# The last count and the mask of batch 1 taken from ScalarE's Sign pass, with all engine sequences in a new order

**Trace summary.** The page is one execution under the profiler, slowest core; times in us unless marked ns, Lnnn a source line. Parts: engine busy times, 40 slices in busy tenths (PEclk is TensorE's granted clock), DMA queues, the critical chain, the costliest instruction groups (busy, mean ns, idle before and its releaser), DMA issues.

```text
span 269.8 us, 3680 instructions
## 1 busy us (share of the span) xinstructions
PE 215.5 (80%) x947; PEld 105.0 (39%) x958; DVE 215.6 (80%) x379; ACT 192.0 (71%) x325; POOL 171.2 (63%) x324
## 2 busy tenths in 40 slices
PE   7744501503986896799999999999999999999985
PEld 7212101402733352343445444444544444444432
DVE  0368987998879998997999899897988787488381
ACT  2488995999999999998988967663619185241420
POOL 2045798885886868788977778886661823408330
PEclk9965755565799999999999999999999999999999
DMA  4999999979849478364104044306096115190675
GB/s 129 392 348 386 388 327 188 420 187 214 151 81 161 78 88 157 69 117 90 31 1 79 2 78 88 88 0 101 10 244 140 39 36 140 19 197 12 125 201 206
DMA packets 78998, 39.18 MB, mean 145 GB/s; under 512 B 67968, under 2 KB 70272, under 8 KB 78464
## 3 DMA queue, kind: packets, MB, share of 16 engines
q1 hardware_dynamic: 78976, 38.94, 58.6%
HBM read 17.96 MB, written 4.19 MB: 82 GB/s over the span
## 4 chain that ended last, share of the span: by engine, by line
PE 31%; ACT 20%; issue 15%; DVE 15%; POOLq 6%; POOL 6%; DMA 4%; DVEq 3%; ACTq 0%
PE U L394 10%; PE DN L413 10%; PE G L380 9%; ACT junk_c L491 6%; ACT S L540 5%; DVE S L741 4%; DMA S<-S 3%; ACT WdT L533 3%; DVE amh L746 2%; DVE m L607 2%; ACT sg L516 2%; ACT junk_x L505 1%; PE TR L413 1%; POOLq L911 1%; POOL X L935 1%
## 5 line engine op out<-in xcount | busy, mean ns | idle before, releaser
L380 PE MATMUL G<-WgT,xqT 128*128 128x512 bf16 x256 | 60.5, 379 | 4.7 <-ACT sg L516 4.6
L516 ACT ACTIVATE sg<-G,gsc 128x1024 f32<-128x1024 f32 x32 | 35.6, 1112 | 40.2 <-PE G L380 36.1
L394 PE MATMUL U<-WuT,xqT 128*128 128x512 bf16 x256 | 60.5, 379 | 1.7 <-DVE S L741 1.2
L491 ACT ACTIVATE junk_c<-rows,srch 128x512 int8<-128x512 f32 (+1 forms) x72 | 51.1, 716 | 5.0 <-POOL srch L904 3.3
L741 DVE TENSOR_TENSOR S<-U,sg 128x1024 f32<-128x1024 f32 x32 | 39.0, 1218 | 14.2 <-PE U L394 11.6
L1000 POOL TENSOR_SCALAR S<-S,qh 128x2048 int16<-128x2048 f32 x15 | 31.1, 2076 | 24.7 <-DVE qh L790 23.0
L413 PE MATMUL DN<-WdT,S 128*128 128x512 bf16 x198 | 45.7, 379 | 0.5
L380 PEld LDWEIGHTS G<-WgT,xqT 128*128 128x128 bf16 x256 | 24.5, 98 | 36.4 <-issue 5.5
L394 PEld LDWEIGHTS U<-WuT,xqT 128*128 128x128 bf16 x256 | 24.5, 98 | 33.7 <-DVE S L741 5.0
L746 DVE TENSOR_REDUCE amh<-S 128x1 f32<-128x2048 f32 x15 | 34.0, 2270 | 0.1
L524 ACT ACTIVATE junk_h<-S 128x2048 int8<-128x2048 f32 x16 | 30.5, 1903 | 3.7 <-DVE S L741 3.6
(11 more groups left out here) (144 smaller groups left out, 376.8 us busy)
## 6 DMA issues: line engine op xcount, KB each, us to landing
S<-in_L_ffn_w_gate SPq DMA_DIRECT2D x4, 1024.0 KB, 9.2
X<-in_x SPq DMA_DIRECT2D x4, 1024.0 KB, 10.5
S<-in_L_ffn_w_up SPq DMA_DIRECT2D x4, 1024.0 KB, 14.7
S<-in_L_ffn_w_down SPq DMA_DIRECT2D x4, 1024.0 KB, 6.4
out<-X SPq DMA_DIRECT2D x16, 256.0 KB, 2.8
C<-in_ctx SPq DMA_DIRECT2D x2, 256.0 KB, 6.7
C<-in_ctx SPq DMA_DIRECT2D x1, 512.0 KB, 11.0
S<-S SPq DMA_TRANSPOSE x17, 4.3
```

What stands on the lines that cost most here:

```text
L380: last = nc.tensor.matmul(G[:, c * 512:(c + 1) * 512], xqT[:, t, k, :], WgT[:, 4 * n:4 * n + 4, k, :], start=(k == 0), stop=(k == KD - 1))
L394: last = nc.tensor.matmul(U[:, c * 512:(c + 1) * 512], xqT[:, t, k, :], WuT[:, 4 * n:4 * n + 4, k, :], start=(k == 0), stop=(k == KD - 1))
L491: A(junk_c[:, j, :].bitcast(U8) if r == ROUNDS else junk_c[:, j, :], ROWS[a % 2][:, j, :], ACT.Sign, bias=nthr[:, j:j + 1], accum_out=cs[: ...
L516: A(sg[:, u % 2, :], G[:, :], ACT.Silu, scale=gsc[:, b % 2, t:t + 1]).then_inc(silu_done, 1)
```

**Starting point.**

| | before |
|---|---|
| median of 3 runs | 272.76 us |
| profiled execution | 272.7 us |
| its span | 269.8 us |
| TensorE busy (matmul) | 215.5 us, 80% |
| VectorE busy | 215.6 us, 80% |
| ScalarE busy | 192.0 us, 71% |
| GpSimd busy | 171.2 us, 63% |
| chain that ended last | PE 31%, ACT 20%, issue 15%, DVE 15% |

**Reference program.**

```
x   : 4 x 512 x 512, ctx : 4 x 512 x 128, w_gate, w_up : 2048 x 512, w_down : 512 x 2048
sim  = (ctx Wq^T)(ctx Wk^T)^T / (sqrt(32) * 4)             per batch, 512 x 512
thr  = k-th largest of each row of sim, k = int(0.3 * 512) = 153
A    = sigmoid(sim) * (sim >= thr);   A = (A + A^T) / 2
x    = x + (1 - g) * layernorm(x) + g * A                  g = sigmoid(gamma_raw)
y    = layernorm(x)
x    = x + bitlinear(silu(bitlinear(y, w_gate)) * bitlinear(y, w_up), w_down)
bitlinear(v, w): v by rmsnorm, quantised per row to 8 bits; w quantised to -1, 0, 1 by its mean |w|
```

**Modification.** Batch 1 joins `ACT_LAST`: ScalarE makes a fifth round of four Sign passes in batch 1, and VectorE's ranking there uses `rank_signs`, which has no count pass of its own. All engine sequences are given in a new order. The functions stay as they are. Cut to the parts that are spoken of:

```diff
-    ACT_LAST = (2, 3)
+    ACT_LAST = (1, 2, 3)
...
 # SyncE
-            w_load(0, w_gate, 0); w_load(0, w_gate, 1); w_load(0, w_gate, 2); c_load(0, 1, 2); c_load(1, 2, 4)
-            w_load(0, w_gate, 3); x_load(0); x_load(1); w_load(1, w_up, 0); w_load(1, w_up, 1); w_load(1, w_up, 2)
...
+            w_load(0, w_gate, 0); w_load(0, w_gate, 1); w_load(0, w_gate, 2); w_load(0, w_gate, 3)
+            w_load(1, w_up, 0); c_load(0, 1, 2); c_load(1, 2, 4); x_load(0); w_load(1, w_up, 1)
...
 # ScalarE
-            evac_hT(0); evac_GT(0); w_abs(0, 1); sims(0, 0); sims(0, 1); sims(0, 2); sims(0, 3); evac_hT(1)
-            counts(0, 0, 0); counts(0, 0, 1); counts(0, 1, 0); counts(0, 1, 1); counts(0, 2, 0); evac_GT(1)
-            counts(0, 2, 1); sims(1, 0); counts(0, 3, 0); counts(0, 3, 1); tanhs(0, 0); tanhs(0, 1); sims(1, 1)
-            w_abs(1, 0); w_abs(1, 1); sims(1, 2); sims(1, 3); tanhs(0, 2); w_abs(1, 2); tanhs(0, 3); w_abs(1, 3)
-            counts(1, 0, 0); counts(1, 0, 1); counts(1, 1, 0); w_round(1, 0); counts(1, 1, 1); counts(1, 2, 0)
-            w_round(1, 1); w_round(1, 2); counts(1, 2, 1); counts(1, 3, 0); centre(0, 0); x_squares(0, 0)
-            centre(0, 1); x_squares(0, 1); centre(0, 2); x_squares(0, 2); centre(0, 3); x_squares(0, 3)
-            evac_hT(2); counts(1, 3, 1); tanhs(1, 0); tanhs(1, 1); tanhs(1, 2); evac_GT(2); w_abs(2, 3)
-            w_abs(2, 0); w_round(1, 3); w_abs(2, 1); sims(2, 0); w_abs(2, 2); sims(2, 1); tanhs(1, 3); silu(0)
...
+            evac_hT(0); evac_GT(0); sims(0, 0); sims(0, 1); sims(0, 2); sims(0, 3); w_abs(0, 1); counts(0, 0, 0)
+            counts(0, 0, 1); counts(0, 1, 0); counts(0, 1, 1); evac_hT(1); counts(0, 2, 0); counts(0, 2, 1)
+            counts(0, 3, 0); counts(0, 3, 1); evac_GT(1); w_abs(1, 0); w_abs(1, 1); w_abs(1, 2); w_abs(1, 3)
+            sims(1, 0); sims(1, 1); sims(1, 2); tanhs(0, 0); sims(1, 3); tanhs(0, 1); tanhs(0, 2); tanhs(0, 3)
+            w_round(1, 0); w_round(1, 1); counts(1, 0, 0); counts(1, 0, 1); w_round(1, 2); counts(1, 1, 0)
+            counts(1, 1, 1); w_round(1, 3); counts(1, 2, 0); counts(1, 2, 1); centre(0, 0); x_squares(0, 0)
+            centre(0, 1); x_squares(0, 1); centre(0, 2); x_squares(0, 2); counts(1, 3, 0); evac_hT(2)
+            centre(0, 3); x_squares(0, 3); counts(1, 3, 1); evac_GT(2); counts(1, 4, 0); counts(1, 4, 1)
+            tanhs(1, 0); w_abs(2, 3); w_abs(2, 0); tanhs(1, 1); sims(2, 0); w_abs(2, 1); tanhs(1, 2); silu(0)
...
 # VectorE
-            w_scale(0); w_quant(0, 0); w_quant(0, 1); w_quant(0, 2); x_stats(0, 2, 3); rank(0, 0); rank(0, 1)
-            rank(0, 2); rank(0, 3); sim_stats(1, 0, 1); sim_stats(1, 2, 3); note_misses(0); threshold(0)
-            general_path(0); w_scale(1); masked(0, 0); masked(0, 1); masked(0, 2); masked(0, 3); x_stats(1, 0, 1)
...
+            w_quant(0, 0); x_stats(0, 0, 1); x_stats(0, 2, 3); w_quant(0, 1); rank(0, 0); rank(0, 1); rank(0, 2)
+            w_scale(1); rank(0, 3); sim_stats(1, 0, 1); sim_stats(1, 2, 3); note_misses(0); threshold(0)
+            general_path(0); masked(0, 0); masked(0, 1); masked(0, 2); w_quant(0, 2); w_quant(0, 3); masked(0, 3)
...
```

More of the change, by code:

```diff
@@ L440, in _ @@
[L440 to L449, removed]
@@ L450, in _ @@
[L450 to L452 removed]
+            a_transposes(0, 1); a_transposes(0, 2); a_transposes(0, 3); pre(2); pre_g(2); sims(2, 0); warm(8, 0)
+            warm(8, 1); gate(0); up(0); miss_total(1); sims(2, 1); gate(1); w_total(2); sims(2, 2); sims(2, 3)
@@ new lines, in _ @@
+            a_transposes(1, 0); up(1); a_transposes(1, 1); gate(2); a_transposes(1, 2); a_transposes(1, 3); up(2)
+            gate(3); up(3); pre(3); gate(4); up(4); gate(5); up(5); down(0, 0); gate(6); up(6); down(0, 1)
+            gate(7); up(7); pre_g(3); gate(8); sims(3, 0); miss_total(2); sims(3, 1); up(8); sims(3, 2); gate(9)
+            down(1, 0); down(1, 1); sims(3, 3); up(9); gate(10); up(10); gate(11); up(11); a_transposes(2, 0)
+            a_transposes(2, 1); a_transposes(2, 2); down(2, 0); down(2, 1); gate(12); up(12); a_transposes(2, 3)
@@ new lines, in _ @@
+            gate(13); up(13); down(3, 0); down(3, 1); gate(14); up(14); down(4, 0); down(4, 1); gate(15); up(15)
+            down(5, 0); down(5, 1); gate(16); up(16); gate(17); up(17); gate(18); up(18); gate(19); miss_total(3)
+            down(6, 0); up(19); down(6, 1); gate(20); up(20); down(7, 0); down(7, 1); gate(21); a_transposes(3, 0)
+            a_transposes(3, 1); up(21); a_transposes(3, 2); a_transposes(3, 3); gate(22); up(22); down(8, 0)
+            down(8, 1); gate(23); up(23); down(9, 0); gate(24); up(24); gate(25); up(25); down(9, 1); gate(26)
@@ L454, in _ @@
+            up(26); gate(27); up(27); gate(28); up(28); gate(29); down(10, 0); down(10, 1); gate(30); up(29)
+            gate(31); down(11, 0); down(11, 1); up(30); down(12, 0); down(12, 1); up(31); down(13, 0); down(13, 1)
+            down(14, 0); down(14, 1); down(15, 0); down(15, 1)
         @block.scalar
@@ L560, in _ @@
[L560 to L574, removed]
@@ new lines, in _ @@
+            w_round(2, 2); w_round(2, 3); centre(1, 0); silu(2); squares(0); counts(2, 0, 0); counts(2, 0, 1)
+            silu(3); centre(1, 1); counts(2, 1, 0); counts(2, 1, 1); silu(4); counts(2, 2, 0); x_squares(1, 0)
+            counts(2, 2, 1); x_squares(1, 1); centre(1, 2); centre(1, 3); silu(5); counts(2, 3, 0); squares(1)
+            silu(6); counts(2, 3, 1); counts(2, 4, 0); evac_hT(3); counts(2, 4, 1); silu(7); x_squares(1, 2)
+            x_squares(1, 3); evac_GT(3); sims(3, 0); sims(3, 1); silu(8); tanhs(2, 0); tanhs(2, 1); tanhs(2, 2)
@@ new lines, in _ @@
+            squares(2); sims(3, 2); squares(3); silu(9); tanhs(2, 3); sims(3, 3); counts(3, 0, 0); silu(10)
+            silu(11); squares(4); squares(5); centre(2, 0); counts(3, 0, 1); counts(3, 1, 0); silu(12)
+            centre(2, 1); counts(3, 1, 1); counts(3, 2, 0); silu(13); x_squares(2, 0); x_squares(2, 1)
+            centre(2, 2); counts(3, 2, 1); counts(3, 3, 0); counts(3, 3, 1); centre(2, 3); x_squares(2, 2)
+            silu(14); counts(3, 4, 0); counts(3, 4, 1); silu(15); x_squares(2, 3); squares(6); squares(7)
@@ L577, in _ @@
+            silu(16); silu(17); tanhs(3, 0); silu(18); silu(19); squares(8); tanhs(3, 1); tanhs(3, 2); tanhs(3, 3)
+            silu(20); silu(21); squares(9); centre(3, 0); centre(3, 1); x_squares(3, 0); x_squares(3, 1)
+            centre(3, 2); centre(3, 3); x_squares(3, 2); x_squares(3, 3); silu(22); silu(23); squares(10)
+            silu(24); silu(25); squares(11); silu(26); silu(27); silu(28); squares(12); squares(13); silu(29)
+            silu(30); silu(31); squares(14); squares(15)
         @block.vector
@@ L837, in _ @@
[L837 to L841, removed]
@@ new lines, in _ @@
+            x_stats(1, 0, 1); x_stats(1, 2, 3); x1(0, 0); x1(0, 1); w_quant(1, 0); x1(0, 2); x1(0, 3)
+            x_absmax(0, 0); x_scale(0, 0); x_absmax(0, 1); x_scale(0, 1); w_quant(1, 1); x_absmax(0, 2)
+            x_scale(0, 2); x_absmax(0, 3); x_scale(0, 3); x_cast(0, 0); rank(1, 0); rank(1, 1); rank(1, 2)
+            rank(1, 3); w_quant(1, 2); w_quant(1, 3); note_misses(1); threshold(1); x_cast(0, 1); general_path(1)
+            masked(1, 0); x_cast(0, 2); x_cast(0, 3); masked(1, 1); masked(1, 2); w_scale(2); masked(1, 3); mul(0)
@@ new lines, in _ @@
+            rank(2, 3); note_misses(2); mul(7); threshold(2); sim_stats(3, 0, 1); final(0); h_absmax(3)
+            h_scale(3); h_cast(2); mul(8); general_path(2); masked(2, 0); masked(2, 1); sim_stats(3, 2, 3); mul(9)
+            final(1); masked(2, 2); masked(2, 3); mul(10); h_absmax(4); h_floor(1); mul(11); x1(2, 0); x1(2, 1)
+            h_cast(3); h_scale(4); h_absmax(5); h_scale(5); x_stats(3, 0, 1); x1(2, 2); mul(12); x1(2, 3)
+            final(2); h_cast(4); mul(13); h_cast(5); x_stats(3, 2, 3); final(3); h_absmax(6); x_absmax(2, 0)
@@ new lines, in _ @@
+            x_absmax(2, 1); x_absmax(2, 2); x_absmax(2, 3); x_scale(2, 0, 1, 2, 3); mul(14); rank(3, 0)
+            h_scale(6); final(4); x_cast(2, 0, 1); x_cast(2, 2, 3); rank(3, 1); mul(15); rank(3, 2); h_absmax(7)
+            h_scale(7); mul(16); h_cast(6); rank(3, 3); mul(17); final(5); note_misses(3); h_absmax(8); mul(18)
+            h_cast(7); threshold(3); general_path(3); mul(19); h_floor(2); masked(3, 0); final(6); masked(3, 1)
+            masked(3, 2); h_scale(8); h_absmax(9); masked(3, 3); mul(20); final(7); h_cast(8); x1(3, 0); x1(3, 1)
```

97 lines of the change are left out of this document (43 added, 54 removed).

**Forecast.** ScalarE was taken to set the pace from about 47 us until TensorE is fully fed. Up to 5.4 us of filled waits against 2.8 us added gave at most 2.6 us, counted as 1.7: 271.1 us, range 268.3 to 274.6.

**After the run.** Run time went down by 1.4%.

The changed kernel takes 268.92 us (median of 4 runs, 268.73 to 269.16) against 272.85 us (4 runs, 272.71 to 273.06) of the kernel before on the same chip: a ratio of 0.986, 95% interval 0.984 to 0.988, 3.9 us less. Its profiled execution took 268.8 us with a span of 267.0 us; the spans of the two profiled executions differ by 2.8 us (269.8 to 267.0). That of the kernel before was one of its shortest: over 93 further executions its span was 269.7 to 271.9 us, median 270.7, and that of the changed kernel 266.9 to 267.6 us, median 267.2, over ten. What time and span differ by, 1.7 to 3.2 us, lies outside the instructions. So the two traces that are compared here show 2.8 us of the 3.9.

The account below looks back on a forecast made before the run.

Parts of the forecast that it names:

- the four added Sign passes: Batch 1's count passes put on ScalarE at 0.71 us spacing: about 2.8 us added to an engine without idle time.
- the new order: Rearranged sequences before 47 us, filling up to 5.4 us of ScalarE's waiting; part lost in new GpSimd and DMA waits.
- what leaves VectorE is not at the end of the chain there: Between 47 and 66 us: VectorE's removed count passes were taken not to end the chain, with ScalarE pacing.
- VectorE's 3.2 us: Four count passes of batch 1, 0.81 us each, taken off VectorE: about 3.2 us.
- the filled waits: ScalarE before 47 us: 2.06 us for a gate-weight load, 3.32 us for batch 1's first threshold; up to 5.4 us fillable.
- The moment at which TensorE is fully fed, plus a fixed amount of work: Whole kernel: time is when ScalarE finishes counts, weight rounding and first silu passes, plus fixed matmul work.
- the orders differ little: Behind 131 us: both orders leave TensorE nearly the same work; no size given.
- The way to the other side: Roundings too late to fill the waits, added passes delay first gate and up products 2.8 us: 275.6 us; slower 0.26.

**Why the prediction was right in direction and wrong in cause.**

**The direction was right, the size was not.** Forecast were 271.1 us, 1.7 us less than before; measured were 268.92 us, 3.9 us less. That the direction came out right is in part luck. The forecast counted the four added Sign passes as a loss of 2.8 us which the new order more than makes up for; but the new order without them took 274.64 us, 2 us more than before, and adding them to it, with the count passes taken off VectorE, brought 5.2 us.

**The main cause of the measured outcome is VectorE's path through batch 1.** The four count passes that leave VectorE lie on the path to the end. The way goes ranking, masks, transposes on TensorE, the second up product, the second product of silu and up on VectorE. The ranking shrank from 10.55 to 7.1 us; its end moved from 76.22 to 73.97 us, the end of the fourth mask from 86.36 to 83.07 us, the second up product from 87.36 to 84.27 us and VectorE's second product from 90.25 to 86.30 us. The proof is the changed kernel with four passes of the same length put back on VectorE, all else the same: 274.15 us, 4.7 us more than the 269.44 us of the changed kernel run again, and slower than the kernel before beside it (ratio 1.007). The last mask then ended 4.3 us later, and VectorE's second product started 5.05 us later.

**The step that failed:** "what leaves VectorE is not at the end of the chain there". The prediction took ScalarE's full occupation between 47 and 66 us (18.92 of 19.00 us) as a sign that ScalarE alone sets the pace up to the point where TensorE is fed, and gave VectorE's 3.2 us the value zero. But the passes lie at 65.67 us, at the edge of that window, where the work goes over to VectorE; and TensorE's own timeline of before showed a wait of 1.26 us for VectorE's last mask, at 86.42 us, directly ahead of the second up product. In the new order the term measured 4.7 us, put back as added passes, and 5.2 us, taken out by the change itself, more than the 3.2 us of the passes. With the passes added the ranking ended 2.8 us later, but operations behind it took longer, and the first mask came 4.0 us later and the last ended 4.3 us later.

**A part of that price is TensorE's clock.** Where the masks came late, TensorE waited, and its granted clock fell from 1.00 (2.4 GHz) to 0.50 (1.2 GHz). In the new order without the Sign passes it waited 2.64 us for the last mask, and the second up product behind it took 3.60 instead of 1.89 us: of the 5.4 us by which VectorE's second product was late against the changed kernel, 3.8 us came with the mask and 1.7 us behind it. Before and after the change this product ran at full clock, so the clock is no part of the difference between these two traces.

**The terms that it did price came out smaller.** Of the filled waits it counted up to 5.4 us; undone one at a time in the changed kernel they cost 0.6 us (evictions behind the gate-weight pass again, a difference not clear of the noise) and 2.3 us (roundings behind batch 1's first counts again). The first was mis-sized because the evictions, once ahead of the weight pass, wait for TensorE instead: batch 0's first count began 0.7 us earlier, at 16.13 instead of 16.85 us, and not the forecast 2 us. Of the Sign passes it counted 2.8 us; four further, shorter passes on ScalarE (0.52 us each, without the sum) cost 1.7 us. The balance, 2.9 - 1.7 = 1.2 us, is near the 1.7 us of the forecast only because both sides were too large; what was missing is VectorE.

**The parts do not add up, and that is a result.** The new order without the Sign passes took 274.64 us, the Sign passes in the old order 275.1 us: each slower than before (272.85 us) by about 2 us, together faster by 3.9 us. In the old order the ranking with Sign passes ended at 75.96 us, no later than before, but the added passes push ScalarE's rounding of the up weight from 73.35 to 76.48 us, VectorE waits 1.36 us for it behind the ranking, and the last mask ends 2.35 us later, at 88.71 us. In the new order the roundings stand ahead of the counts. It puts all four masks and the scale of the third weight ahead of VectorE's first product, which pays only when the ranking ends early: without the Sign passes that product started at 86.76 us, with them at 82.99 us, where it was before the change. In the new order alone the last mask ended only 0.5 us later than before; that its wait brought half a clock on the second up product accounts for most of the 2 us by the rows, but no run held the clock there to show it.

**Two other explanations were tried, and one is only half out.** With the passes back on VectorE, TensorE's queue stood still for 2.96 us and its granted clock was 0.50, so that a gate product took 3.62 instead of 1.89 us. With the waiting product moved out of the way the time was 275.64 us, and with TensorE kept at work through the wait 275.97 us. In both the gate product ran at 1.89 us, and TensorE waited 4.32 and 2.01 us for the masks instead, which came no earlier: the blocked queue is not the cause. But behind those waits the second up product ran at about half the clock, 3.60 and 2.97 us. So no run shows what late masks cost at full clock.

**That the first product decides was wrong as well.** Drawn ahead of the masks in the changed kernel, it started at 79.18 instead of 82.99 us, and the time rose to 273.74 us, because the last mask ended at 86.20 instead of 83.07 us and the second up product behind it ran at half the clock (3.62 us).

**"The moment at which TensorE is fully fed, plus a fixed amount of work" holds only roughly.** TensorE's lead over the kernel before was 3.1 us at the second up product, 0.2 us at the sixth (105.13 against 105.31 us), since ScalarE, busy for all of 81 to 116 us in both, paces the gate products there, as the prediction said. It was 1.9 us at the ninth (123.41 against 125.30 us), after the changed kernel had put half of the first down product into a wait of 2.29 us that the kernel before had, and 2.8 us at the last (250.21 against 253.01 us). TensorE was busy for 35.84 of 36.00 us from 131 to 167 us in both kernels, so the prediction's "the orders differ little" behind that holds to within some 0.9 us. Kernels with one front and the other's later sequences, meant to show it directly, took 273.2 to 274.9 us; three of them had new waits of 2.7 to 3.9 us where the orders meet, and the fourth half a clock ahead of it, so the worth of the later order by itself stays open.

**The way to the other side** that the prediction named, 275.6 us with the roundings too late to fill the waits, is of the right kind: with the Sign passes alone, in the old order, the kernel took 275.1 us, and it was a rounding that came late.

**What to carry to other kernels.**

An engine that is busy for 99% of a stretch sets the pace of that stretch, not of the handing-over at its end: before an operation there is valued at zero, follow its result on the other engines' timelines until it meets a wait, here TensorE's 1.26 us for the last mask. Find one event behind which versions with the same later order take about the same time (here the second product on VectorE, with 181.5 to 184.2 us left in sixteen kernels and runs) and price changes by how far they move it; between two orders compare the same products, since there a lead of 3.1 us was down to 0.2 us and back at 2.8 us. Look at the clock behind a wait, too: in the new order alone the late mask cost 3.8 us itself and 1.7 us through half a clock. And moving work between engines and ordering it anew have to be tried together: here each alone lost 2 us, and both won 3.9 us.

**What the runs showed of the hardware.**

- The masking of one row tile (128x512 f32, two operands in SBUF and one scalar per row) took 0.74 to 0.75 us in most places and up to 1.75 us in others: with the first product drawn forward three in a row took 4.08 us, the last of them 1.75, and in the new order without the Sign passes two took 2.77 us, the second of them 1.75, both beside GpSimd's work on tiles of that size. The Trainium skill, "GPSIMD Engine Reference", 1. Specifications, says that GpSimd shares its SBUF interfaces with VectorE, with contention for instructions that have two SBUF inputs; these durations agree with it. But two masks of the kernel before took 0.75 us beside GpSimd's scaling (79.34 to 83.38 us), and no run here took GpSimd's work away to show the cause.
- TensorE's granted clock was 0.50 (1.2 GHz) behind waits of 2.64, 2.60 and 4.32 us for the masks, and the eight products of the second up product took 3.60, 3.62 and 3.60 us instead of 1.89. The length of the wait does not settle it: ahead of the same gate product TensorE waited 2.29 us in the kernel before and in the one with the old front and the new later order; the first went on at 1.00 and took 1.89 us, the second at 0.56 and took 2.99 us.
- Between the reduction of the misses to one flag on VectorE and the first mask behind it lie about 1.3 us without an instruction on VectorE (78.66 + 0.15 to 80.14 us before, 76.95 + 0.15 to 78.39 us after). The trace names GpSimd's scaling of the tile as releaser; between the two VectorE also decides on the branch to the general search. Where the first product, which takes nothing from GpSimd, stood behind the flag, the gap was 1.68 us and no releaser is named. That speaks for the branch, but no run took the branch away.
